# Scatters of a two-block kernel: each of a group's last three pairs is issued when the pair in front of it has landed

## The chip, the cores and the metric

The kernel runs on one core of a Trainium2 chip. Its time is the device time of one execution in microseconds. Three runs of the kernel before took 570.86 (median), 568.62 and 578.88 us. Beside them one execution was profiled; every row below is from that one.

## What is computed

The input x has 16 sequences of 256 tokens with 128 numbers each, 4096 tokens in all, float32. Two blocks follow each other. Each adds to x a product of a sequence mixer and a gate.

```
xn = layernorm(x);  x = x + linear_attention(xn) * silu(moe0(xn))
xn = layernorm(x);  x = x + ttt(xn)              * silu(moe1(xn))
```

- `moe0` has 8 experts with 64 hidden columns. All are computed for all tokens and the two that the gate picks are kept.
- `ttt` is a layer that learns while it runs: in each sequence a matrix W takes one gradient step per token and is then applied. The kernel turns this recurrence into matrix products and the inverse of a triangular matrix in tiles of 128 tokens.
- `moe1` has 8 experts with 512 hidden columns. Each token goes to its two best, weighted by their softmax values over the sum of both.

## The kernel before, in words

**Groups.** The 4096 tokens are worked in 8 groups of 512, each four tiles of 128 rows. A first pass takes every group through block 0, the routing of block 1 and the ttt layer. A second part, the units, works the experts of `moe1` on rows sorted by expert. An end adds the results.

**The order.** Each engine runs a list of steps written out by hand. OPEN0 starts, PERIOD is run once for each of eight further rounds, CLOSE ends the first pass. A step carries a letter for its stage, and LAG (line 65) says how many rounds behind that stage is: in one period PE, DVE, ACT and POOL work on up to five groups at once. Each engine executes its list strictly in order, and semaphores, one for each kind of result, hold it up until an input is there.

**The scatters.** To sort the rows by expert, the kernel writes every token's row twice (once for each chosen expert) to the DRAM tensor `routed`. The rows lie in the tile `send` (two buffers, used by turns), the row numbers in `slot`. A scatter is one indirect DMA that POOL issues: 128 rows of 130 float32, 66.5 KB. Step "send t" issues the pair for tile t (one scatter for each choice), so that a group has four pairs, "send 0" to "send 3", and the run 64 scatters. Each scatter adds 16 to the semaphore `rows_sent` when it has landed.

**What stands behind them on POOL.** In PERIOD POOL has five kinds of steps, in this order: "one", "landed", "copies", and "send 0" to "send 3". So behind the last scatter of a group come, in the next round:

- "one" (line 531): copies the identity into `xinvT`, and signals `one_ready`. It belongs to the same group as the sends in front of it.
- "landed" (line 535): waits until all scatters of the groups so far have landed and passes it on as `rows_landed`, which the DVE waits for before it overwrites a `send` buffer, two groups later.
- "copies" (lines 541 and 543): fills the ids and the second copy of the rows of the next group into the other `send` buffer.

In CLOSE the order is "landed" for group 7, "one" for group 6, "copies" for group 7, "send 0" and "send 1", "one" for group 7, "send 2" and "send 3", and then the wait for all of them (line 570).

**Who waits for "one".** The DVE's step "gram_n" masks the product in psC into `nT` (line 1321), copies it into the identity under a mask (line 1325, waits for `one_ready`) and transposes (line 1328, which signals `xinv0_ready`). Right behind it the DVE has "resid" (line 1296) and "lg1" (lines 1148 and 1149), whose end is the signal `lg1_read`. PE waits for `lg1_read` in the first matmul of "hid0 0" (line 694) and for `xinv0_ready` in "half1" (line 788).

**Who waits for the last scatters.** SyncE writes eight filling blocks once the DVE has made the table of units (line 400), reads the table into registers, and waits for `rows_landed` at 8 groups (line 404) before it loads the first unit (line 410).

Of the kernel before, what the change touches and what calls it, by code (L numbers as in the profile page):

```python
# [57 lines left out]
CHOICES = 2  # L58
# [33 lines left out]
def two_block_kernel(nc, x, W_qkv, W_out, b_out, gate_w, w1_0, b1_0, w2_0, b2_0,  # L92
# [15 lines left out]
    GROUP_SENDS = 16 * CHOICES * TILES  # L108
# [10 lines left out]
    with ctx:  # L119
# [195 lines left out]
        def wait_on(eng, name, value):  # L315
            eng.wait_ge(S[name], value + SEEDED.get(name, 0))
# [125 lines left out]
        def _(pool):  # L442
# [77 lines left out]
            def work(step, g):  # L520
                par = g % 2

                def ready(*names):
                    for n in names:
                        wait_on(pool, n, g + 1)
                    pool.sem_inc(apart, 1)

                if step == "one":

                    ready("kT_ps")  # L530
                    pool.tensor_copy(xinvT[par][:, :, :], ident[:, :].unsqueeze(1).broadcast_to([P, TILES, P])
                                     ).then_inc(S["one_ready"], 1)
                elif step == "landed" and g:

                    pool.wait_ge(S["rows_sent"], g * GROUP_SENDS)
                    pool.sem_inc(S["rows_landed"], 1)
                elif step == "copies":

                    ready("xn1_ready")
                    for c in range(CHOICES):  # L540
                        pool.tensor_copy(send[par][:, c, :, COL_ID:COL_ID + 1].bitcast(I32),
                                         ids[:, c, g * TILES:(g + 1) * TILES].unsqueeze(2))
                    pool.tensor_copy(send[par][:, 1, :, 0:D],
                                     send[par][:, 0, :, 0:D]).then_inc(S["copy_sent"], 1)
                elif step.startswith("send"):
                    t = int(step[4:])
                    if g == 0 and t == 0:
                        pool.wait_ge(ring_given, 1)
                    ready("copy_sent", "weights_ready", "slots_ready")
                    for c in range(CHOICES):  # L550
                        pool.indirect_dma_start(  # L551
                            routed[:, :], bass.IndirectOffsetOnAxis(ap=slot[par][:, c, t:t + 1], axis=0),
                            send[par][:, c, t, :], None).then_inc(S["rows_sent"], 16)
# [14 lines left out]
            def unit_work(what, k=0):  # L568
# [3 lines left out]
                elif what == "out":  # L572
                    send_results(k, k % 2)

            first_pass(pool, work, unit_work)
            send_results(E - 1, 1)
            pool.wait_ge(table_ready, 1)
# [894 lines left out]
```

## Time and profile before

| | us |
|---|---|
| median of three runs | 570.86 |
| fastest and slowest run | 568.62, 578.88 |
| the profiled execution | 568.05 |
| its span | 566.3 |
| PE busy, matmul | 468.6 (83%) |
| PE busy, weight loads | 396.4 (70%) |
| DVE busy | 308.4 (54%) |
| ACT busy | 188.6 (33%) |
| POOL busy | 168.4 (30%) |
| mean granted TensorE clock | 0.933 of full speed |

The span is what the profile covers, and the profiled execution's own time is 1.75 us longer. A busy PE is not a PE at its peak, since matmuls are pipelined. In the profile's cut into 40 slices of 14.2 us, POOL's scatters lie between 86.6 and 353 us, the units between about 360 and 542 us.

### The profile page before, as it was taken

The numbers are of one execution on the slowest core, as the hardware profiler recorded it, in microseconds if no ns is written. First come the engines' busy times: TensorE is split into PE (matmuls) and PEld (weight loads), VectorE is DVE, ScalarE is ACT, GpSimd is POOL, SyncE is SP. The second block draws the span as 40 slices with busy tenths as digits, with TensorE's granted clock in tenths as the row PEclk, the third lists the DMA queues.
The fourth block names the chain that finished last, engine by engine and source line by source line (L and its number), as shares of the span: only waits on it lengthen the run. The fifth ranks groups of instructions, "written<-read, shape, count | busy, mean of one in ns | idle before, by whom it ended". The sixth has DMA issues, their size and how long they took to land.

```text
span 566.3 us, 10211 instructions
## 1 busy us (share of the span) xinstructions
PE 468.6 (83%) x3176; PEld 396.4 (70%) x3176; DVE 308.4 (54%) x1097; ACT 188.6 (33%) x464; POOL 168.4 (30%) x251
## 2 busy tenths in 40 slices
PE   2439495979979969979889899898999989999824
PEld 2326484868868957967768788897888878888701
DVE  6983656686576585774865775232223333333327
ACT  2113233333234324324233121234344444444502
POOL 8500006051060150240421505002444444454420
PEclk9999787988989999989999868699999999999968
DMA  7995001000010010000000103100222222222158
GB/s 202 316 207 73 1 1 38 2 29 9 1 39 1 6 35 1 15 25 2 28 11 6 34 0 113 40 11 29 57 57 67 60 59 63 64 63 62 57 195 268
DMA packets 37140, 33.22 MB, mean 59 GB/s; under 512 B 5348, under 2 KB 29800, under 8 KB 37096
## 3 DMA queue, kind: packets, MB, share of 16 engines
q1 hardware_dynamic: 31920, 23.48, 16.3%
q0 software_dynamic: 4352, 8.99, 4.8%
q8 instruction: 23, 0.38, 0.3%
q10 hardware_dynamic: 824, 0.21, 0.2%
q14 instruction: 21, 0.17, 0.1%
HBM read 17.32 MB, written 15.34 MB: 58 GB/s over the span
## 4 chain that ended last, share of the span: by engine, by line
PE 69%; DVE 11%; issue 8%; ACT 5%; another core or an unknown queue 3%; DMA 2%; ACTq 1%; SPq 0%; DVEq 0%; POOL 0%; POOLq 0%
PE psA L857 12%; PE psB L870 7%; PE psB L694 6%; PE psB L706 5%; PE psC L788 4%; PE psC L802 4%; PE psD L802 3%; PE psD L788 2%; PE psC L751 2%; ACT h1T L1032 2%; PE psA L647 2%; PE psC L757 1%; PE psB L720 1%; PE psB L847 1%
## 5 line engine op out<-in xcount | busy, mean ns | idle before, releaser
L551 POOL DMA_INDIRECT routed<-send,slot x64 | 66.0, 1032 | 194.8 <-DVE send L1250 144.3
L560 POOL DMA_INDIRECT results<-nat,y_to x72 | 70.0, 972 | 119.1 <-DVE nat L1402 104.9
L857 PE MATMUL psA<-xuT,w_all 128*128 128x256 f32 x288 | 73.1, 397 | 9.7 <-issue 4.9
L870 PE MATMUL psB<-w_all,h1T 128*128 128x128 f32 x576 | 70.5, 275 | 0.7 <-issue 0.7
L857 PEld LDWEIGHTS psA<-xuT,w_all 128*128 128x128 f32 x288 | 52.6, 193 | 22.2 <-ACT h1T L1032 13.0
L870 PEld LDWEIGHTS psB<-w_all,h1T 128*128 128x128 f32 x576 | 67.1, 192 | 1.0 <-ACT h1T L1032 0.9
L1032 ACT ACTIVATE h1T<-psA,b1T 128x256 f32<-128x256 f32 x144 | 57.0, 475 | 27.4 <-PE psB L870 15.7
L1374 DVE TENSOR_SCALAR xu<-ring 128x256 f32 (+1 forms) x38 | 11.2, 295 | 76.4 <-DMA ring<-routed 57.3
L694 PE MATMUL psB<-xnT,w_l 128*128 128x512 f32 x64 | 36.3, 650 | 0.0
L1023 ACT ACTIVATE xuT<-psB 128x256 f32<-128x256 f32 x37 | 14.2, 384 | 62.5 <-PE psB L847 56.9
L962 ACT ACTIVATE hg0T<-psB,b1T 128x512 f32<-128x512 f32 x32 | 22.0, 687 | 33.8 <-PE psB L696 33.8
L706 PE MATMUL psB<-w_l,hg0T 128*128 128x128 f32 x256 | 32.9, 281 | 0.0
L706 PEld LDWEIGHTS psB<-w_l,hg0T 128*128 128x128 f32 x256 | 31.1, 192 | 0.3
L712 PE MATMUL psB<-ident,send 128*128 128x128 f32 x32 | 7.4, 376 | 26.8 <-issue 15.5
L788 PE MATMUL psC<-xinv,nT 128*128 128x64 f32 x192 | 27.9, 292 | 1.7 <-ACT crossT L989 1.3
L712 PEld LDWEIGHTS psB<-ident,send 128*128 128x128 f32 x32 | 4.7, 184 | 33.5 <-issue 21.3
L802 PE MATMUL psC<-xinvT,pn 128*128 128x64 f32 x192 | 27.5, 290 | 0.8 <-ACT pn L1007 0.7
L1386 DVE TENSOR_TENSOR nat<-psB,b_all 128x256 f32<-128x256 f32 x36 | 15.2, 423 | 22.7 <-PE psB L870 22.5
L802 PEld LDWEIGHTS psC<-xinvT,pn 128*128 128x128 f32 x192 | 25.9, 209 | 2.3 <-issue 1.9
L788 PEld LDWEIGHTS psC<-xinv,nT 128*128 128x128 f32 x192 | 25.8, 209 | 2.5 <-ACT crossT L989 1.4
L696 PEld LDWEIGHTS psB<-selT,expert_of 128*128 128x128 bf16 x128 | 10.1, 100 | 19.4 <-issue 19.4
L802 PEld LDWEIGHTS psD<-xinvT,pn 128*128 128x128 f32 x128 | 17.0, 204 | 9.3 <-issue 8.7
(235 smaller groups left out, 901.0 us busy)
## 6 DMA issues: line engine op xcount, KB each, us to landing
ring<-routed SPq DMA_DIRECT2D x38, 130.0 KB
w_all<-results SPq DMA_DIRECT2D x16, 256.0 KB, 5.4
routed<-ring SPq DMA_DIRECT2D x24, 130.0 KB, 8.2
w_all<-in_L_ffn_W_dram SPq DMA_DIRECT2D x1, 2048.0 KB, 16.7
out_dram<-x_all SPq DMA_DIRECT2D x8, 256.0 KB, 2.6
results<-nat,y_to POOLq DMA_INDIRECT x72
routed<-fill SPq DMA_DIRECT2D x8, 130.0 KB
routed<-send,slot POOLq DMA_INDIRECT x64
```

Of the source, the lines that this page charges most:

```text
L551: pool.indirect_dma_start(routed[:, :], bass.IndirectOffsetOnAxis(ap=slot[par][:, c, t:t + 1], axis=0), send[par][:, c, t, :], None).then_ ...
L560: pool.indirect_dma_start(results[:, :], bass.IndirectOffsetOnAxis(ap=y_to[:, par, a:a + 1], axis=0), yw[:, par, a, :], None).then_inc(S[f ...
L694: mm(psB[:, j % 2, :], w, xT0[:, :], start=True, stop=False)
L706: mm(o, hg0T[:, j, col(t)], w2_l0[:, j, :], start=(j == 0), stop=False)
L788: last = mm(packed(ps, lv)[:, t], nT[par][:, t, :], blocks(xinv[par], lv, 0)[:, t], start=True, stop=True)
L802: last = mm(packed((psC, psD)[c][:, 1, :], lv)[:, t], pn[c][:, t, :], blocks(xinvT[par], lv, 1)[:, t], start=True, stop=True)
L857: last = mm(psA[:, j // 2, (j % 2) * UNIT:(j % 2 + 1) * UNIT], w1_all[:, e, j * P:(j + 1) * P], xuT[:, :], start=True, stop=True)
L870: last = mm(psB[:, 1, col(a)], h1T[:, k, a * P:(a + 1) * P], w2_all[:, f * JF + k, :], start=(k == 0), stop=(k == JF - 1))
L962: f(hg0T[:, j, :], psB[:, j % 2, :], ACT.Gelu, bias=b1T[:, HT + j:HT + j + 1]).then_inc(S["hg0_ready"], 1)
L1023: f(xuT[:, :], psB[:, 0, 0:UNIT], ACT.Copy).then_inc(S["xuT_ready"], 1)
L1032: f(h1T[:, j, :], psA[:, j // 2, (j % 2) * UNIT:(j % 2 + 1) * UNIT], ACT.Gelu, bias=b1T[:, n:n + 1]).then_inc(S["gelu_ready"], 1)
L1386: v.tensor_tensor(yb[:, :, :], tiles(psB[:, 1, :], HALVES), b2_all[:, f:f + 1, :].broadcast_to([P, HALVES, D]), ALU.add).then_inc(S["yb_re ...
```

## The change

In step "send t" for t of 1, 2 and 3, POOL waits, before it issues the two scatters, until `rows_sent` shows that all scatters of the earlier groups and the t pairs of this group in front have landed. Nothing is added for t of 0, and no instruction is moved from its place.

```diff
@@ -547,6 +547,8 @@
                     if g == 0 and t == 0:
                         pool.wait_ge(ring_given, 1)
                     ready("copy_sent", "weights_ready", "slots_ready")
+                    if t:
+                        pool.wait_ge(S["rows_sent"], g * GROUP_SENDS + 16 * CHOICES * t)
                     for c in range(CHOICES):
                         pool.indirect_dma_start(
                             routed[:, :], bass.IndirectOffsetOnAxis(ap=slot[par][:, c, t:t + 1], axis=0),
```

`GROUP_SENDS` is 16 * CHOICES * TILES = 128, one group's share of the semaphore, and 16 * CHOICES is 32, one pair's.

On POOL one group's stretch reads as follows before (-) and now (+), with the names in brackets being the semaphores that a row waits for; "one" (line 531) and "copies" (lines 541, 543) stand behind the sends:

```order
-L551 DMA routed<-send,slot 34816x130 [waits slots_ready,copy_sent,weights_ready]
-L551 DMA routed<-send,slot 34816x130
-L551 DMA routed<-send,slot 34816x130 [waits slots_ready,copy_sent,weights_ready]
-L551 DMA routed<-send,slot 34816x130
+L553 DMA routed<-send,slot 34816x130 [waits slots_ready,copy_sent,weights_ready]
+L553 DMA routed<-send,slot 34816x130
+L553 DMA routed<-send,slot 34816x130 [waits slots_ready,copy_sent,weights_ready,rows_sent]
+L553 DMA routed<-send,slot 34816x130
+L553 DMA routed<-send,slot 34816x130 [waits slots_ready,copy_sent,weights_ready,rows_sent]
+L553 DMA routed<-send,slot 34816x130
 L531 COPY xinvT<-ident 128x512 [waits kT_ps]
 L541 COPY send<-ids 128x4 [waits rows_sent,xn1_ready]
```

The rows keep their places; the first scatter of the second, third and fourth pair (the last two of them are alike, and "one" follows) has one semaphore more.

On the DVE, which the change leaves as it is, the rows around the wait for "one" are these, in every period:

```order
L1336 COPY_PREDICATED xinvT<-mask_lv,psD 128x16x16 [waits join4_ps]
L1341 STREAM_TRANSPOSE xinv<-xinvT 128x512 [waits xinvT4_ready]
L1321 SCALAR_TENSOR_TENSOR nT<-psC,mask_n 128x512 [waits n_ps]
L1325 COPY_PREDICATED xinvT<-mask_lv,nT 128x256 [waits one_ready,n_ready]
L1328 STREAM_TRANSPOSE xinv<-xinvT 128x512 [waits xinvT0_ready]
L1296 TENSOR_TENSOR res<-psB,cb 128x512 [waits res_ps]
L1148 TENSOR_REDUCE max_lg<-psB 128x4 [waits res_ps]
L1149 TENSOR_TENSOR d_lg<-psB,max_lg 128x32 [waits dve_order]
```

Nothing moved here; the fourth row is the one that waits for POOL.

On PE the rows that wait for those of the DVE are these:

```order
L763 MATMUL psC<-kT 128x128 [waits n_ready]
L764 MATMUL psC<-qT,kT 128x128
L763 MATMUL psC<-kT 128x128
L764 MATMUL psC<-qT,kT 128x128
L694 MATMUL psB<-xnT_0,w_l 128x512 [waits selT_ready,lg1_read,res_ready]
L696 MATMUL psB<-selT,expert_of 128x128 x4
L788 MATMUL psC<-xinv,nT 128x64 [waits xinv0_ready,cross_ready]
```

Nothing moved here either.

## Rows read from the trace of the kernel before

**Rows 1.** The page: the span, and the chain that ended last by engine.

```profile
span 566.3 us, 10211 instructions
PE 69%; DVE 11%; issue 8%; ACT 5%; another core or an unknown queue 3%; DMA 2%; ACTq 1%; SPq 0%; DVEq 0%; POOL 0%; POOLq 0%
```

**Rows 2.** The page, costliest groups: busy, mean ns of one | idle before, what ended it.

```profile
L551 POOL DMA_INDIRECT routed<-send,slot x64 | 66.0, 1032 | 194.8 <-DVE send L1250 144.3
```

**Rows 3.** POOL's timeline, groups 0 and 1: start us, us, ..., [idle before <-releaser].

```profile
86.64 1.21 POOL L551 DMA_INDIRECT routed<-send,slot  x1 [17.64 <-issue]
...
95.89 0.97 POOL L551 DMA_INDIRECT routed<-send,slot  x1 [0.30 <-issue]
...
98.45 0.32 POOL L541 COPY send<-ids 128x4 int32<-128x4 int32 x2 [0.96 <-DMA routed<-send,slot]
...
128.48 0.62 POOL L531 COPY xinvT<-ident 128x512 f32<-128x512 f32 x1
130.21 0.32 POOL L541 COPY send<-ids 128x4 int32<-128x4 int32 x2 [1.11 <-DMA routed<-send,slot]
```

**Rows 4.** DVE's timeline: a release of POOL's copies, and one of its scatters.

```profile
66.41 1.12 DVE L1141 TENSOR_SCALAR send<-x_all,mv,rstd 128x128 f32<-128x128 f32 x4
...
156.46 0.17 DVE L1250 TENSOR_TENSOR send<-top,norm 128x8 f32<-128x8 f32 x1
```

**Rows 5.** POOL's timeline: what those two released, and the end of group 2.

```profile
67.71 0.72 POOL L541 COPY send<-ids 128x4 int32<-128x4 int32 x2 [44.80 <-DVE send L1141]
...
157.45 0.98 POOL L551 DMA_INDIRECT routed<-send,slot  x1 [26.38 <-DVE send L1250]
...
166.52 1.51 POOL L551 DMA_INDIRECT routed<-send,slot  x1 [0.30 <-issue]
169.16 0.61 POOL L531 COPY xinvT<-ident 128x512 f32<-128x512 f32 x1 [1.13 <-remote]
```

**Rows 6.** POOL's timeline, the end of group 6.

```profile
318.53 0.97 POOL L551 DMA_INDIRECT routed<-send,slot  x1 [0.30 <-issue]
322.86 0.61 POOL L531 COPY xinvT<-ident 128x512 f32<-128x512 f32 x1 [3.36 <-DMA routed<-send,slot]
```

**Rows 7.** POOL's timeline: the last scatter of group 7, and the last of all.

```profile
352.01 0.97 POOL L551 DMA_INDIRECT routed<-send,slot  x1 [0.30 <-issue]
...
541.11 0.97 POOL L560 DMA_INDIRECT results<-nat,y_to  x1 [0.30 <-issue]
```

**Rows 8.** SyncE's timeline: the first unit's load, and the first result's.

```profile
358.30 0.40 SPq L410 DMA_DIRECT2D ring<-routed  x1
...
543.43 1.77 SPq L431 DMA_DIRECT2D w_all<-results  x4
```

**Rows 9.** DVE's timeline: the row that waits for "one", in groups 0, 1, 2, 6.

```profile
99.06 0.83 DVE L1325 COPY_PREDICATED xinvT<-mask_lv,nT 128x256 f32<-128x256 int32 x1
...
101.35 0.19 DVE L1149 TENSOR_TENSOR d_lg<-psB,max_lg 128x32 f32<-128x32 f32 x1
...
133.51 0.74 DVE L1325 COPY_PREDICATED xinvT<-mask_lv,nT 128x256 f32<-128x256 int32 x1
...
172.67 0.74 DVE L1325 COPY_PREDICATED xinvT<-mask_lv,nT 128x256 f32<-128x256 int32 x1
...
324.22 0.74 DVE L1325 COPY_PREDICATED xinvT<-mask_lv,nT 128x256 f32<-128x256 int32 x1
324.99 0.71 DVE L1328 STREAM_TRANSPOSE xinv<-xinvT 128x512 f32<-128x512 f32 x1
```

**Rows 10.** PE's timeline: the rows that wait for these, groups 0, 2, 6.

```profile
102.04 1.02 PE L694 MATMUL psB<-xnT,w_l 128*128 128x512 f32 x2
...
177.22 1.08 PE L694 MATMUL psB<-xnT,w_l 128*128 128x512 f32 x2
...
326.81 1.11 PE L788 MATMUL psC<-xinv,nT 128*128 128x64 f32 x8
```

**Rows 11.** Stretches: length, PE busy (count), granted clock, DMA share, GB/s.

```profile
163.00:166.00 3.00, 0.59 (x2) 1.00 0.18 60
166.00:170.00 4.00, 3.31 (x10) 0.57 0.10 33
```

## The prediction

> **What bounds the kernel now.** I read the page first. The chain of waits puts 69% of the span on PE and nothing that shows on POOL [rows 1]; the 64 scatters are 66.0 us of POOL's time, with 194.8 us of idle time in front of them [rows 2]. So POOL's own time costs nothing as long as what is queued behind the scatters is not late. The question is how late it gets, and I went to the timelines: POOL's for the pace of a group and for how long a landing takes, DVE's and PE's for who needs the step "one" behind the scatters and how much room it has, SyncE's for the last group.
>
> **What a group costs now.** A scatter keeps POOL for 0.97 us and the next starts 0.30 us later, landed or not [rows 3, 5, 6]. A group's eight take 95.89 + 0.97 - 86.64 = 10.2 us [rows 3].
>
> **The price of one added wait.** No row shows a scatter that waits for a landing, so it is put together from three.
> - Landing. In group 0 the last scatter ends at 96.86, and the copies, which wait for all to have landed, start at 98.45: 1.59 us. In group 1 it is 130.21 - 128.48 = 1.73 us ("one" starts where the last scatter ends) [rows 3]. Both hold POOL's waking. Copies wake 67.71 - (66.41 + 1.12) = 0.18 us after the DVE releases them [rows 4, 5]. That leaves 1.41 to 1.55, say 1.48 us.
> - Waking. A scatter released by the DVE starts 157.45 - (156.46 + 0.17) = 0.82 us after it, not 0.18 [rows 4, 5]. I take the 0.82, since the new wait stands directly in front of a scatter.
> - The 0.30 us that passed there anyway go off.
>
> 1.48 + 0.82 - 0.30 = 2.0 us for a wait, **6.0 us for a group**, since each has three.
>
> Bounds. Below: at the end of the units POOL's last scatter ends at 542.08 and SyncE starts the next transfer, which needs it landed, at 543.43 [rows 7, 8]; less one waking of 0.18 that is at most 1.17 us of landing, and 5.1 us a group. If a scatter's preparation also ran ahead of its wait, so that it woke in 0.18, it would be 3 * (1.17 + 0.18 - 0.30) = 3.2 us. Above: in group 6 the step behind the landing began 3.36 us after the last scatter [rows 6]; 3 * (3.36 - 0.18 + 0.82 - 0.30) = 11.1 us. I take 6.0, as two of the three landings seen behind a full group agree on it.
>
> The Trainium skill speaks against the change: "DMA: Bandwidth & Descriptors", section "Anatomy of one DMA — SWDGE (gpsimd) path", gives a DMA of POOL a fixed cost of about 2.0 us, mostly the receipt of the write, plus bytes at 436 GB/s. That is an estimate of 2.15 us for 66.5 KB, or 1.18 us behind the 0.97; a group would pay 5.1 us by it. The trace agrees within 0.4 us.
>
> **Group 0: on the path.** "one" would end at 96.86 + 6.0 + 0.62 = 103.5 instead of 97.5. The DVE needs it at 99.06 [rows 9], so L1325 starts 4.5 us late, at 103.6. All that the DVE does behind it moves along, with no idle time between: L1149, whose end PE waits for, ends at 101.54 + 4.5 = 106.1 [rows 9]. PE's L694 stood at 102.04 [rows 10], so PE, which has had no reason to wait there, stands **4.1 us**. After a stop of 3.06 us in a later period (163.6 to 166.65) PE's granted clock went from 2.4 to 1.2 GHz for part of 166 to 170: mean 0.57, with 3.31 us busy [rows 11], worth 0.43 * 3.31 = **1.4 us**. A stop of 4.1 should bring that on too.
>
> **Group 1: hidden.** "one" ends at 129.1 + 6.0 = 135.1, L1325 is 1.7 us late [rows 3, 9]. That is less than the room that the next paragraph finds.
>
> **Groups 2 to 5: just hidden.** The rows of group 2 repeat in 3, 4 and 5, within 0.1 us counted from each group's first scatter. The last scatter ends at 168.03, and is long itself (1.51 for 0.97), and "one" starts only at 169.16 [rows 5] although its operand was there. Part of the 6.0 us is therefore covered. "one" would start at 174.0, end at 174.6, and L1325 start at 174.7 instead of 172.67: 2.0 us late. L1149 ends 2.4 us behind L1325's start, at 177.1; PE's L694 stands at 177.22 [rows 9, 10]. Cost **0**, with 0.1 us to spare, or 0.6 if the long scatter becomes an ordinary one. This is what decides between one per cent and three.
>
> **Group 6: on the path.** "landed" stands ahead of "one" here. The scatters end at 319.50 + 6.0 = 325.5, have landed 1.7 us later, and "one" ends at 327.8, so that L1325 starts at 327.9 instead of 324.22. L1328 ends at 325.70 + 3.7 = 329.4; PE's L788 stood at 326.81 [rows 6, 9, 10]: **2.7 us**. I count no clock here.
>
> **Group 7: hidden.** Two of its waits stand ahead of "send 2" and "send 3", one ahead of "send 1", and "one", which waits for its own operand, leaves a gap ahead of "send 2" anyway. Its last scatter ends at 352.98 and the units' first load, the only one to wait for it, starts at 358.30 [rows 7, 8]. Two waits of 2.0 us and a landing of 1.2 bring it to 358.2 at most, and less as that gap is used too. SyncE's eight filling transfers run beside it and could add some tenths to each landing. Cost 0. The `send` buffers are overwritten two groups later; what waits for that has tens of us. The units have no added wait.
>
> **The sum.** 4.1 + 1.4 + 2.7 = 8.2 us, on the profiled execution's 568.05 (span 566.3): 576.3. The median of the runs is 2.8 us above that execution, the fastest 0.6; I add 1.7 and forecast **578.0 us**.
>
> **Rivals.**
> 1. *The waits are nearly free.* If a wait costs 3.2 / 3 us, group 0 pays 1.3 us, no clock, group 6 nothing: 568.05 + 1.3, about 571 as a median. For it: POOL may prepare behind the wait. Against it: the five starts of scatters behind the DVE's L1250 that I read all come 0.8 us after it, as the one of rows 4 and 5. 14%.
> 2. *Clearly slower: the room of groups 2 to 5 runs out.* From about 7 us a group (2.3 for a wait) each of four periods stops PE as group 0's does. At 7: 5.1 + 1.4, 0.4 to 0.9 for each of four, 0.3 in group 1, 3.7 in group 6, 12 to 14 us, 582 as a median. At 11.1: 9.1, 4.4, four times 4.5, 9.4, and 1.4 of clock for six stops, 49 us, near 619. For it: rows 6, where a landing was twice as long with no transfer of SyncE beside it; and only 0.1 us to spare. Against it: in groups 2 to 5 the copies behind "one" never waited for a landing, so those were under 1.7 us. 25%, nearly all of it below 592.
> 3. *Faster: fewer collisions.* The last scatter of group 2 takes 1.51 us for 0.97 and "one" waits 1.13 us for nothing named [rows 5], while the DVE normalises. Scatters that come later would leave that stretch. Nobody on the path waits for either now, so I see at most 1 us of it, 567 to 570. The skill's "GPSIMD Engine Reference", section "8. Key points", says that POOL and the DVE contend for SBUF interfaces, which fits the long scatter; by that rule the spread-out scatters could as well meet other DVE work. 4%, with 3% for more than 2%.
> 4. *The change does nothing*, since a pair has landed before the next is due. It would need a landing within 0.30 us against 1.4 seen [rows 3]. Below 1%, counted in the first.
>
> The forecast's own case, 3 to 11 us over before, keeps 57%; its range is 572 to 582. The range that holds 8 in 10 is **571 to 591**. About 2% is what a measurement of this kernel can tell from no change, 11.4 us here. Faster by that 0.03; slower 0.26; within 0.71.
>
> **What would show it.** In the changed profile each scatter that opens a second, third or fourth pair has about 2.3 us idle in front of it, released by a DMA; a group takes 16.2 us; L1325 of group 0 waits for "one" 4.5 us and PE's L694 behind it 4.1 us, with the clock down for some 3 us. Group 2's L694 must show no wait, and the first unit's load must still be released by the table. I am wrong if the idle time is below 1.6 us (rival 1) or above 2.6 (rival 2), if PE takes the stop in group 0 without losing it (a later wait swallows it), or if landings beside other transfers are far longer.

## The result

| | before | changed |
|---|---|---|
| median of 10 runs, us | 570.26 | 574.41 |
| fastest and slowest run, us | 567.16, 580.63 | 571.97, 576.74 |
| profiled execution, us | 568.05 | 572.86 |

The changed kernel is slower by a ratio of 1.0087 with a 95% interval of 1.0062 to 1.0113: 3.5 to 6.4 us, where 8.2 were forecast. That is within 2% and clear of the noise. Some executions of a kernel are 1.5% or more longer than its fastest (580.63 above); the ratios leave them out, and one of the profiles below, that of the kernel "wait ahead of the others", is of such an execution.

The page of the changed kernel answers to [rows 1, 2] with these lines (line numbers behind the edit are two higher):

```profile
span 571.1 us, 10211 instructions
PE 61%; DVE 15%; issue 10%; POOL 4%; DMA 4%; ACT 3%; ACTq 2%; SPq 0%; POOLq 0%; DVEq 0%
L553 POOL DMA_INDIRECT routed<-send,slot x64 | 65.0, 1015 | 206.6 <-DVE send L1252 120.6
```

POOL, at 0% of the chain before, holds 4% of it now, and the DMA 4% for 2%. The 3% of "another core or an unknown queue" in [rows 1] are gone; they come back below. The wait totals of POOL (engine, line, released by: us in total, times, longest) show the added waits, and those of SyncE show that the last group's landing did reach the first unit's load, for 0.3 us:

```profile
POOL routed L553 <- DMA routed<-send,slot: 42.2, 23, 2.9
...
SPq L408 <- POOLq L573: 0.3, 1, 0.3
```

23 waits of 1.83 us in the mean; the 24th (group 7, "send 2") lies behind "one" and shows 0.27. POOL's timeline of group 0, where the first scatter starts at 84.22:

```profile
88.65 0.97 POOL L553 DMA_INDIRECT routed<-send,slot  x1 [1.88 <-DMA routed<-send,slot]
...
92.54 0.97 POOL L553 DMA_INDIRECT routed<-send,slot  x1 [1.65 <-DMA routed<-send,slot]
...
96.39 0.97 POOL L553 DMA_INDIRECT routed<-send,slot  x1 [1.61 <-DMA routed<-send,slot]
97.67 0.97 POOL L553 DMA_INDIRECT routed<-send,slot  x1 [0.30 <-issue]
98.63 0.63 POOL L531 COPY xinvT<-ident 128x512 f32<-128x512 f32 x1
100.23 0.32 POOL L541 COPY send<-ids 128x4 int32<-128x4 int32 x2 [0.97 <-DMA routed<-send,slot]
```

The group takes 98.64 - 84.22 = 14.4 us instead of 10.2 [rows 3]. The rows that answer to [rows 9, 10], DVE's in groups 0 and 6 and PE's in 0, 5 and 6:

```profile
99.44 0.73 DVE L1327 COPY_PREDICATED xinvT<-mask_lv,nT 128x256 f32<-128x256 int32 x1 [3.29 <-POOL xinvT L531]
327.95 1.20 DVE L1327 COPY_PREDICATED xinvT<-mask_lv,nT 128x256 f32<-128x256 int32 x1 [2.89 <-POOL xinvT L531]
101.91 2.04 PE L696 MATMUL psB<-xnT,w_l 128*128 128x512 f32 x2 [2.49 <-DVE res L1298]
293.90 1.10 PE L696 MATMUL psB<-xnT,w_l 128*128 128x512 f32 x2 [1.62 <-DVE res L1298]
330.04 1.53 PE L790 MATMUL psC<-xinv,nT 128*128 128x64 f32 x8 [2.16 <-DVE xinv L1330]
```

These are three new stops of PE, 6.3 us in all. The first two are on "hid0 0" and the third is on "half1". A fourth stop was there before and got longer, PE's wait for the rows of "xt1" in group 2 (before, then changed):

```profile
126.83 1.11 PE L712 MATMUL psB<-ident,send 128*128 128x128 f32 x4 [1.34 <-issue]
128.46 0.66 PE L714 MATMUL psB<-ident,send 128*128 128x128 f32 x4 [3.14 <-DVE send L1143]
```

The L696 of group 0 takes 2.04 us for two matmuls where the one of group 5 takes 1.10: the clock is down behind the stop.

**The stretches.** Cut at PE's first row of "xt1" (L712 before, L714 now) of each group, from group 1 to the first result of the units, the two traces read (length, PE busy, granted clock, DMA share, GB/s). Before:

```profile
93.68:126.83 33.15, 30.06 (x200) 0.86 0.06 20
126.83:166.65 39.82, 36.76 (x277) 0.93 0.05 14
166.65:205.56 38.91, 35.83 (x276) 0.96 0.05 15
205.56:244.53 38.97, 34.48 (x276) 1.00 0.05 15
244.53:283.77 39.24, 36.01 (x276) 0.96 0.05 15
283.77:318.31 34.54, 30.90 (x239) 1.00 0.05 17
318.31:381.27 62.96, 59.45 (x392) 0.78 0.14 38
```

Changed:

```profile
91.05:128.46 37.41, 30.03 (x201) 0.90 0.06 17
128.46:167.22 38.76, 35.90 (x276) 0.95 0.05 15
167.22:205.79 38.57, 35.64 (x277) 0.96 0.05 15
205.79:242.96 37.17, 34.25 (x277) 0.98 0.05 16
242.96:284.54 41.58, 38.61 (x277) 0.89 0.04 14
284.54:319.26 34.72, 30.85 (x240) 1.00 0.05 17
319.26:384.81 65.55, 61.37 (x392) 0.77 0.14 38
```

The first stretch, with group 0's "one", has 4.3 us more, and the last, with group 6's, 2.6 more. That much was forecast. Two things were not. Three of the middle stretches got *shorter* (by 1.1, 0.3 and 1.8), and one got 2.3 longer with no stop in it, at a clock of 0.89 for 0.96.

A stretch's idle time is its length less PE's busy time; the time at the lower level (1.2 of 2.4 GHz) is twice the length by what the clock lacks to 1. Half of the latter is taken as what it costs, an estimate that holds where PE is busy all through it. Over the seven stretches the changed kernel has 27.1 us idle against 24.1, and 55.2 us at the lower level against 48.8: 3.0 + 6.4 / 2 = 6.2 us, and the sum of the lengths is 293.8 against 287.6, 6.2 more. The rest of the span differs by -1.4 (-2.6 ahead of these stretches, of which 2.4 lie ahead of the first scatter, and +1.3 behind them), which leaves the 4.8 us between the two profiled executions. The 6.4 us at the lower level are one execution against one; how far this figure scatters is said below the table of the experiments.

### The profile page after: what moved, and what is told of

The parts are those of the page before. It is cut to its first block, busy times and chain, and to the rows that moved or that the text cites. A ratio compares the mean times of both kernels' runs of the same rounds, so it can differ in the third digit from the quotient of the medians.

```text
span 571.1 us, 10211 instructions
## 1 busy us (share of the span) xinstructions
PE 471.6 (83%) x3176; PEld 400.7 (70%) x3176; DVE 304.5 (53%) x1097; ACT 189.9 (33%) x464; POOL 168.2 (29%) x251
## 4 chain that ended last, share of the span: by engine, by line
PE 61%; DVE 15%; issue 10%; POOL 4%; DMA 4%; ACT 3%; ACTq 2%; SPq 0%; POOLq 0%; DVEq 0%
PE psA L859 12%; PE psB L872 8%; PE psB L696 6%; PE psC L790 4%; POOL routed L553 4%; PE psC L804 3%; PE psB L708 3%; PE psD L804 2%; DVE stats L1124 2%; PE psB L849 1%; PE psB L698 1%; ACT h1T L1034 1%; PE psA L649 1%; PE psA L656 1%; PE psD L790 1%
## 5 line engine op out<-in xcount | busy, mean ns | idle before, releaser
L696 PE MATMUL psB<-xnT,w_l 128*128 128x512 f32 x64 | 36.7, 656 | 4.1 <-DVE res L1298 4.1
L1025 ACT ACTIVATE xuT<-psB 128x256 f32<-128x256 f32 x37 | 14.2, 384 | 62.5 <-PE psB L849 53.3
L964 ACT ACTIVATE hg0T<-psB,b1T 128x512 f32<-128x512 f32 x32 | 22.0, 687 | 38.9 <-PE psB L698 38.9
L714 PE MATMUL psB<-ident,send 128*128 128x128 f32 x32 | 7.1, 361 | 27.8 <-DVE send L1143 27.8
L714 PEld LDWEIGHTS psB<-ident,send 128*128 128x128 f32 x32 | 4.5, 179 | 33.8 <-DVE send L1143 33.8
L698 PEld LDWEIGHTS psB<-selT,expert_of 128*128 128x128 bf16 x128 | 10.2, 101 | 19.6 <-issue 19.6
L1343 DVE STREAM_TRANSPOSE xinv<-xinvT 128x512 f32<-128x512 f32 x32 | 22.8, 711 | 1.1
```

The lines of the kernel that those rows point to most:

```text
L696: mm(psB[:, j % 2, :], w, xT0[:, :], start=True, stop=False)
L698: last = mm(psB[:, j % 2, col(t)], expert_of[:, t, j, :], selT[par][:, :], start=False, stop=(t == TILES - 1))
L964: f(hg0T[:, j, :], psB[:, j % 2, :], ACT.Gelu, bias=b1T[:, HT + j:HT + j + 1]).then_inc(S["hg0_ready"], 1)
L1343: v.transpose(xinv[par][:, :, :], xinvT[par][:, :, :]).then_inc(S[f"xinv{lv}_ready"], 1)
```

## The experiments

Theory A is the forecast's: the cost is PE's stops where the DVE waits for a late "one". B: it comes with all eight groups. C, formed after the first four: the time at the lower clock decides as much as the stops. D, formed after the next four: the burst of eight scatters holds up ACT, and a pause in it is a gain. All ratios are against the kernel before, in runs on the same chip. The last three columns are from one profiled execution each, in us over the seven stretches above: their length, PE's idle time, and the time at the lower clock.

| kernel | ratio (95%) | length | PE idle | lower clock |
|---|---|---|---|---|
| before | 1 | 287.6 | 24.1 | 48.8 |
| changed | 1.0087 (1.0062 to 1.0113) | 293.8 | 27.1 | 55.2 |
| waits in group 0 | 1.0147 (1.0111 to 1.0183) | 301.7 | 27.0 | 76.1 |
| waits in group 6 | 1.0070 (1.0037 to 1.0103) | 297.1 | 26.3 | 65.2 |
| waits in 1 to 5 and 7 | 0.9895 (0.9860 to 0.9929) | 283.2 | 24.5 | 36.8 |
| all waits, "one" early | 0.9957 (0.9928 to 0.9986) | 285.9 | 24.8 | 44.5 |
| no waits, "one" early | 0.9978 (0.9948 to 1.0009) | 286.7 | 24.9 | 44.2 |
| wait ahead of the others | 1.0248 (1.0186 to 1.0310) | 308.2 | 34.5 | 75.8 |
| before, PE kept busy | 0.9889 (0.9850 to 0.9928) | 282.4 | 14.4 | 27.4 |
| changed, PE kept busy | 0.9966 (0.9929 to 1.0003) | 284.7 | 15.9 | 30.9 |
| one wait, "send 2" | 0.9938 (0.9909 to 0.9968) | 283.7 | 22.1 | 44.2 |
| one wait, "send 1" | 0.9886 (0.9828 to 0.9943) | 285.1 | 21.6 | 49.4 |
| memset, no wait | 1.0029 (0.9991 to 1.0067) | 290.2 | 25.0 | 51.3 |
| one wait, PE kept busy | 0.9785 (0.9751 to 0.9819) | 279.7 | 12.3 | 26.6 |

In the eleven kernels without added matmuls, length less idle time less half of the lower-clock time is 236 to 240 us, so idle time and clock together account for most of each difference. The last column scatters: six kernels without added matmuls in whose traces PE never stops behind a late "one" (before, both with "one" early, both with one wait, the memset) have 44.2 to 51.3 us in it. The 55.2 of the changed kernel lie little above that, while 76.1, 65.2 and 36.8 lie further off.

### The waits in some groups only

```diff
-                    if t:
+                    if t and g == 0:
```

> The three added waits are kept in group 0 alone. Theory A (the cost is PE's stop in groups 0 and 6, where the DVE waits for a late 'one'): PE stops about 2.5 us at 'hid0 0' of the first period, runs some 4 us at the lower clock behind it, and the kernel is 3 to 4.5 us slower than before (ratio 1.005 to 1.008). Theory B (the cost comes with all eight groups, by slower scatters or in the start of the units): about an eighth of 5 us, ratio 1.000 to 1.002.

```diff
-                    if t:
+                    if t and g == 6:
```

> The three added waits are kept in group 6 alone. Theory A: PE stops about 2.2 us at 'half1' of group 6, its stretch at the lower clock gets longer, and the kernel is 1.5 to 4 us slower than before (ratio 1.003 to 1.007). Theory B: ratio 1.000 to 1.002.

```diff
-                    if t:
+                    if t and g not in (0, 6):
```

> The added waits are kept in groups 1 to 5 and 7, and taken out of 0 and 6. Theory A: L1327 waits up to 2 us for 'one' in these groups but PE does not, or once for 1.6 us; ratio 0.999 to 1.003. Theory B: six eighths of the cost, ratio 1.006 to 1.007.

Measured: 1.0147, 1.0070 and 0.9895. B falls: the two groups of theory A cost, and the six others give 6 us back. But A alone falls too, since it had nothing to say of a gain, and group 0 alone cost 8.4 us where the whole change costs 5.0. In that kernel's trace the stretch of group 0 is 38.75 us, 5.6 over before. Each of the periods behind group 1's, where it is the kernel before instruction for instruction, is still longer, 41.8, 41.4, 41.2 and 36.7 for 38.9, 39.0, 39.2 and 34.5, with 9.2, 6.6, 6.6 and 6.6 us at the lower clock for 3.1, 0, 3.1 and 0. So in this execution time at the lower clock was added in periods that the edit does not touch. It is no feature of this one alone: from the granted clocks of all executions behind the ratio, the kernel has 111 us at the lower clock in the mean over its whole span, and the kernel before 94. The ratio of this run lies above what was expected of it (1.005 to 1.008), and that of the third run below (0.999 to 1.003).

### "one" out of the way

```diff
-LAG = {"S": 0, ...
+LAG = {"O": 2, "S": 0, ...
...
-    "D half4", "C kT", "X xt1", "C qT", "C one", "A ln0", ...
+    "D half4", "C kT", "X xt1", "C qT", "A ln0", ...
...
-    ... "R send 1", "C join3", ...
+    ... "R send 1", "O one", "C join3", ...
...
-    ... "9 sel", "6 one", "5 turn", ...
+    ... "9 sel", "5 turn", ...
```

> All added waits stay, but POOL executes 'one' of a group between 'send 1' and 'send 2' of that group instead of behind its last scatter. Theory A: no DVE row waits for 'one' any more, PE's two stops go, and the cost with them: ratio 0.998 to 1.002 against the kernel before. Theory B: the late landings and the stretched scatters are still there, ratio 1.006 to 1.010.

> The kernel before, without any added wait, with 'one' between 'send 1' and 'send 2' as in the run before. It is the control of that run. Theory A (late 'one' alone): nothing waited for 'one' in the kernel before, so the ratio is 0.998 to 1.002, and the gain of 0.4% of the run with all waits is chance. Theory C (beside the stops, the time that PE spends at 1.2 GHz decides, and every shift of POOL's work changes it): the ratio is off 1 by 0.3% or more on either side, and half of the difference in low-clock time between the two traces accounts for it.

Measured: 0.9957 with all 24 waits, 0.9978 without any. No row of the DVE waits for "one" in either trace. Expected were 0.998 to 1.002 for the first; it came out a little below. With "one" ahead of the second half of the scatters the waits cost nothing that can be measured (0.9986, 0.9956 to 1.0017, for the one kernel against the other, on different chips), which is theory A's half of the story: a late landing, a stretched burst and a pair in flight at a time are free, and the lateness of what is queued behind the burst is what was paid for. The control is 1.0009 at its upper end, so its own gain is not clear of chance.

### Where the wait stands

```diff
+                    if t:
+                        pool.wait_ge(S["rows_sent"], g * GROUP_SENDS + 16 * CHOICES * t)
                     ready("copy_sent", "weights_ready", "slots_ready")
-                    if t:
-                        pool.wait_ge(S["rows_sent"], g * GROUP_SENDS + 16 * CHOICES * t)
```

> The changed kernel with one thing altered: the wait for the landing stands ahead of the three other waits of 'send t' instead of directly in front of the scatter. It asks why an added wait left 1.60 us of idle time and not the 2.3 forecast. If the 0.64 us by which scatters start later than copies is spent between a satisfied first wait and the scatter, the idle time in front of a pair grows to 2.2 to 2.3 us, a group by 1.9 us, L1327 waits about 5 us in group 0, and the ratio is 1.012 to 1.025. If it belongs to the kind of releaser, it stays 1.60 us and the ratio 1.009.

Measured: 1.0248, and POOL's timeline of group 0 has 2.17 to 2.18 us in front of each later pair, for 1.61 to 1.88:

```profile
90.58 0.97 POOL L553 DMA_INDIRECT routed<-send,slot  x1 [2.18 <-DMA routed<-send,slot]
```

So 0.57 us of the 0.82 that I had taken for a scatter's waking are POOL's way through the three waits behind the one that holds it (all satisfied) and the semaphore increment that ends them. Directly in front of the scatter a wait leaves 1.60 us of idle time at least, as it does in front of a copy. This kernel also gives the price curve a second point: 0.57 us more on each wait, 1.7 on a group, cost 1.6% more of the run. L1327 waits 23.8 us in total, and PE stops four times on "hid0 0" (8.7 us, in groups 0, 3, 4 and 5) and 4.3 us on "half1". Rival 2 of the prediction is real, and it starts there. The 24 waits of this kernel are 54.5 us, 2.27 each: that is the price that was forecast for the changed kernel (2.3 of idle time, 6.0 us a group), and at this price the kernel is 14 us slower than before, not 8.2.

### PE kept busy

```diff
                 elif step == "xt1":
+                    for _ in range({0: 5, 1: 5, 2: 1, 3: 3, 4: 3, 5: 3, 6: 3, 7: 2}[g]):
+                        mm(psB[:, 1, :], ident[:, :], w1_l0[:, :, :].rearrange("d e h -> d (e h)"),
+                           start=True, stop=True)
                     ready("xn1_ready")
```

> The kernel before, with matmuls of no use (128x512, result overwritten) ahead of PE's wait for the normalised rows in 'xt1': 5, 5, 1, 3, 3, 3, 3 and 2 for groups 0 to 7, so that PE is busy through its longest stop of each period. Theory C: the low-clock stretches behind these stops (some 20 us from 90 to 290 us) shrink to below 5 us, and the kernel gains 4 to 10 us, ratio 0.983 to 0.993. Theory A alone says nothing of it: 1.000, or above by what the added matmuls run over.

> The changed kernel with the same added matmuls. It takes most of the clock's part out of the comparison: against the run with these matmuls and no waits, theory A expects 4 to 6 us more (two stops of 2 to 2.5 us and a low-clock stretch behind each), all in the stretches of groups 0 and 6, with the four periods between them within 0.3 us. If the cost in the plain kernels was only an accident of the clock, the two are within 2 us.

Measured: 0.9889 and 0.9966. The first is what theory C expected: without any change to the waits, less time at the lower clock is worth 1.1%. The five stretches from group 1's end to group 6's "xt1" (the second to the sixth above) were, before with these matmuls:

```profile
124.52:162.44 37.92, 37.45 (x283) 0.98 0.05 15
162.44:201.35 38.91, 37.06 (x283) 1.00 0.05 15
201.35:240.32 38.97, 37.06 (x282) 1.00 0.05 15
240.32:279.23 38.91, 37.06 (x282) 1.00 0.05 15
279.23:313.81 34.58, 32.63 (x243) 1.00 0.05 17
```

and changed with them:

```profile
128.92:167.85 38.93, 38.47 (x282) 0.96 0.05 15
167.85:205.07 37.22, 36.82 (x283) 1.00 0.05 15
205.07:242.37 37.30, 36.82 (x282) 1.00 0.05 16
242.37:280.21 37.84, 37.01 (x282) 1.00 0.05 17
280.21:313.28 33.07, 32.55 (x243) 1.00 0.05 16
```

With the clock up in both, the clock's part is gone from four of them and something else stands out: with the added waits the periods are 1.7, 1.7, 1.1 and 1.5 us *shorter*. The expectation said within 0.3. The stretch of group 0, not shown, is 37.05 for 32.05 us, and the last is 63.31 for 61.09. From the run lists of these two kernels (same chip, means 567.7 and 563.7) the ratio of the one to the other is 1.0071 (1.0034 to 1.0107), 4 us. PE's stops in this trace are 4.06 us at "hid0 0" of group 0 and 2.57 at "half1" of group 6. With PE kept busy the waits are still not free, so the cost was no mere accident of the clock; what part of the 4 us is clock these two traces do not settle (30.9 for 27.4 us at the lower level, within the scatter named above).

### What the waits give back

The idle 1.9 us of a middle stretch without waits is mostly one row, PE's "join4" waiting for ACT. ("half4" and "join4" are two products in the inverse of the triangular matrix; ACT copies the result of the first, `psD`, into `pn`, which the second reads.) One period of the kernel before shows it (PE, then ACT, then POOL's "one"; in brackets the idle time and its releaser):

```profile
200.60 1.00 PE L788 MATMUL psD<-xinv,nT 128*128 128x64 f32 x8
208.52 1.07 PE L802 MATMUL psD<-xinvT,pn 128*128 128x64 f32 x8 [1.44 <-ACT pn L1007]
207.99 0.38 ACT L1007 ACTIVATE pn<-psD 128x256 f32<-128x256 f32 x1 [6.26 <-remote]
208.17 0.61 POOL L531 COPY xinvT<-ident 128x512 f32<-128x512 f32 x1 [1.22 <-remote]
```

PE's "half4" ends at 201.6, and ACT, which waits for nothing else, is held for 6.3 us at this place, to 1.0 us behind the end of the burst's last scatter. In the wait totals of ACT it is, of those that repeat, the group of the highest mean, five times, in groups 2 to 6. In group 6 the idle time of 5.7 us is mostly another's: "half4" ends there 1.9 us ahead of the copy. Three of the five lie on the chain that ended last (in `--critical`, 6.2 us each from 201.73, 240.71 and 279.93): they are the 3% that [rows 1] gives to "another core or an unknown queue". The group is absent from the changed kernel (second line), where ACT starts the same copy as soon as it is free (third line, ACT's timeline, 0.04 us behind the end of "half4"):

```profile
ACT pn L1007 <- remote: 30.5, 5, 6.3
ACT pn L1009 <- PE psD L790: 24.5, 8, 6.1
201.98 0.38 ACT L1009 ACTIVATE pn<-psD 128x256 f32<-128x256 f32 x1
```

It costs PE time only where the clock is up. In the kernel before PE's "join4" waits 1.44 and 1.37 us in the two middle periods that have no time at the lower clock, and under 0.3 in the two that have 3.1 us of it. Three runs asked what ends it.

```diff
-                    if t:
+                    if t == 2:
```

> One added wait for each group, ahead of 'send 2', instead of three. Theory D: in the kernel before, ACT's 'half4' copy and POOL's 'one' start in groups 2 to 6 only some 6 and 1 us after PE had their operands, and only while POOL issues eight scatters without a break; any pause in the burst ends that. So ACT's wait of 6.2 us is gone in all five groups, a period without low clock takes 37.2 and not 39.0 us, and 'one' is only 1.3 us later, too little to stop PE in groups 0 and 6 (it would need 1.98 and some 3). Ratio 0.985 to 0.993. Without theory D (the gain of the run with waits in the other groups was the clock's chance): 0.997 to 1.003.

```diff
-                    if t:
+                    if t == 1:
```

> One added wait for each group, ahead of 'send 1', so that the pause lies about 2.3 to 3.9 us behind the first scatter's start, before PE has finished the matmul ('half4', about 5.2 us behind it) that ACT waits for; six scatters follow without a break. If any break within the eight is enough, ACT's 6.2 us are gone as in the run with 'send 2'. If the signals are held back until POOL's next pause, they stay, and end about 1 us behind the last scatter, with the ratio at 0.998 to 1.005.

```diff
+        spare = sb("spare", [P, 8])
...
+                    if t == 2:
+                        pool.memset(spare[:, :], 0.0)
                     for c in range(CHOICES):
```

> No added wait; POOL executes one small memset on a tile that nothing reads ahead of 'send 2'. It tells a pause from the kind of instruction: if a compute instruction between the scatters is enough (as 'one' may have been in the run without waits and 'one' early), ACT's 6.2 us are gone and the ratio is 0.985 to 0.995; if POOL has to stand idle, they stay and the ratio is 0.998 to 1.003.

Measured: 0.9938, 0.9886 and 1.0029. The wait totals of ACT have no hold-up in the first two and all five in the third:

```profile
ACT pn L1010 <- remote: 30.7, 5, 6.2
```

The memset kept POOL's burst as it was (0.12 us of work, and the gap between two scatters stayed at 0.30 in sum):

```profile
238.58 0.12 POOL L552 MEMSET spare<- 128x8 f32 x1
238.89 0.97 POOL L554 DMA_INDIRECT routed<-send,slot  x1 [0.18 <-issue]
```

So a pause of POOL is what helps, not another instruction, and 1.6 us are enough at both places tried. The pause need not be a wait for a landing: the control with "one" early has no added wait, stands 1.4 us in front of "one" in each of groups 2 to 5, and its ACT has no wait on "remote" either. Shorter pauses than that, down to none, were not tried.

The rule has no exception in the fourteen traces. From the end of "half4" to ACT's copy pass 6.3 to 6.4 us in groups 2 to 5 and 1.9 to 2.0 in group 6 in each of the 25 bursts without a pause, and at most 0.7 in each of the 45 with one. Where the first pause lies tells more. If it is ahead of "send 1", before PE's "half4" has even run, ACT starts 0.04 us behind it, though in the kernel with this wait alone six scatters follow unbroken. If it is ahead of "send 2" (one wait there, or the control), ACT starts 0.7 us late, 1.0 us behind the end of the fourth scatter, just as it starts 1.0 us behind the eighth where there is no pause. So after four unbroken scatters ACT is held too, until the pause lets it go; after two and a pause it is not held. That signals are always held until POOL's next pause, which the second of these expectations asked, is refuted.

The ratio with "send 2" lies just outside the 0.985 to 0.993 that were expected. In these two traces "one" of group 0 starts 1.8 to 2.0 us later behind the group's first scatter than before and the DVE waits 0.8 us at this row, "one" of group 6 is no later than before, and PE stops for neither.

### Both together

The edit is the one wait ahead of "send 1" and the matmuls of the kernel "before, PE kept busy".

> One added wait for each group ahead of 'send 1', and the matmuls of no use that keep PE busy ahead of 'xt1', together. If ACT's held-up copies and the low clock are two separate costs, both gains are there: against the run with the matmuls alone (ratio 0.989) the periods of groups 2 to 6 take 37.2 instead of 38.9 us, five times 1.5 us or so, ratio 0.973 to 0.982. If the one wait only gained by moving the clock's low stretches, nothing is left to gain with PE kept busy: 0.986 to 0.992.

Measured: 557.37 us in the median, 0.9785 (0.9751 to 0.9819), the fastest kernel of this study, and faster than both the kernel before and the changed one. Its middle stretches are 37.5, 37.3, 37.4 and 33.4 us. Against the kernel before with the same matmuls it is at 0.9889 (0.9853 to 0.9926), from the two run lists, taken on different chips; against the single wait alone at 0.9896. The two gains add up (0.9886 times 0.9889 is 0.9776), and so they are two. In its trace PE still stops 2.0 us at "hid0 0" of group 0; a kernel without the wait in that group was not tried.

## Why the prediction was right, and where it was not

The direction, the range and the two places were right: slower, by less than 2%, at "hid0 0" of group 0 and "half1" of group 6. That the sum came as near to the measured 5.0 us as it did is in part luck. Measured alone, the waits of group 0 cost 8.4 us (forecast 4.1 + 1.4), those of group 6 cost 4.0 (forecast 2.7), and those of the other six gained 6.0 (forecast 0): two costs too small, against a gain that was not foreseen (together 6.4). And at the forecast's own price of a wait, in the run with the wait ahead of the others, the kernel was 14 us slower.

- **A scatter's pace** stayed 0.97 + 0.30. Right.
- **The price of one added wait** was mis-sized. Forecast 2.0 us more (2.3 of idle time), measured 1.83 of idle time in the mean and 1.60 at least, so 1.5 more; 4.6 us a group instead of 6.0. The landing of 1.4 to 1.6 was right. The failing term is the waking of 0.82, which I read from scatters that had three waits and an increment ahead of them. A wait directly in front wakes like a copy, in 0.2. My lower bounds (3.2 and 5.1) hold it, and the idle time below 1.6 us that I had named as the sign of rival 1 was nearly met. The fixed cost that the Trainium skill gives in "DMA: Bandwidth & Descriptors" ("Anatomy of one DMA — SWDGE (gpsimd) path") made it an estimate of 5.1, nearer than mine, though with the same 0.82 in it.
- **Group 0.** L1327 waited 3.29 us (forecast 4.5), PE 2.49 (forecast 4.1). Both follow from the smaller price: 3 * 1.4 = 4.2 us on POOL. The lower clock behind the stop came, with a granted clock of 0.59 over 101.91 to 105.90, which is 3.3 us at the lower level, where some 3 were forecast.
- **Group 1**: L1327 waited 1.55 (forecast 1.7) and PE did not stop at "hid0 0". Right, but it does stop 1.8 us longer at the "xt1" that follows (1.34 before, 3.14 now), which no term of the sum had.
- **Groups 2 to 5**: L1327 waited 0.79, 2.13, 0 and 2.61 us; PE stopped once, 1.62 us in group 5, where one landing was long. The forecast of 0 was right three times in four, and the fourth is the term of rival 2. The row was to start 2.0 us late; counted from each group's first scatter it starts 0.2, 0.2, 0.6 and 0.8 us later than before, and the rest of its waits is the DVE reaching it sooner. The room itself was over-read: at 5.9 us a group, in the run with the wait ahead of the others, PE stops in three of these four groups (1.24, 1.12 and 2.59 us), where the prediction had 0.1 us to spare at 6.0.
- **Group 6**: L1327 2.89 (forecast 3.7), PE 2.16 (forecast 2.7). **Group 7**: 0.3 us on SyncE, forecast 0.
- **The clock** was mis-sized: forecast 1.4 us behind group 0's stop, measured 3.2 over the pass in the profiled pair, and not where it was forecast. The stretch of group 0's stop has less time at 1.2 GHz than before (7.5 us for 9.3), since a low piece that before began at 121.8 us is missing; the period of group 4, with no stop in it, has 9.1 us for 3.1, and the last stretch 30.2 for 27.7.
- **Missing: the gain.** The prediction looked at who waits on POOL, and never asked who held ACT. ACT's 30.5 us behind "remote" stood in the trace of before, 3% of the chain in [rows 1] were the same waits, and so did its trace on POOL, "one" waiting 1.13 us for nothing named [rows 5], which I put down to contention and worth at most 1 us in rival 3. It was worth 1.1 to 1.7 us for each of four periods with the clock up. In the profiled pair the terms are: new stops 6.3 us (for 6.8 forecast), "xt1" of group 2 +1.8, "join4" -3.0, a wait of PE for ACT's `crossT` in group 7 -1.3 (354.74 before, none now), small ones -0.8, which is the 3.0 us of idle time; the clock +3.2; outside the stretches -1.4. That makes 4.8.

Rival 1, waits nearly free, is refuted as such, though "one" early makes it true. Rival 2 is confirmed as a mechanism by the run with 2.2 us in front of a pair: 1.0248. The changed kernel stayed below it by 0.57 us for each wait. Rival 3 saw that there could be a gain and where its trace on POOL stood; it put it at 1 us at most, looked for it in the scatters and not in ACT, and the whole change came out slower.

**What stays open.** Why unbroken scatters hold ACT and POOL, and from how many on. In groups 2 to 5 both start 0.2 and 0.4 us after the DVE ends its "normalise" row (246.70 in one period), which is some 1 us behind the burst, with PE's signals some 5 us old. In group 6 ACT goes on in the middle of the burst (at 316.49, and the burst ends at 319.50), so there it is not a pause that lets it go. Groups 0 and 1 do not show it with the same burst. No run changed the DVE's rows or the number of scatters in a burst. That the kernel with waits outside groups 0 and 6 gains just by this and the clock is read from its trace (four periods of PE waits on ACT gone, 36.8 us at 1.2 GHz for 48.8), not proved apart.

## What to carry to other kernels

Price an added wait by what is queued behind it on its engine and by who needs that, then look for room. Here three waits of 1.5 us stopped PE for 2 to 2.5 us in the two groups without room, for 1.6 in one other where a landing was long, and in the other five not at this place; moving one copy of 0.6 us ahead of them made them free. Place a wait directly in front of the instruction that it guards, behind the ones that are long satisfied: 0.57 us each time. Before you call an engine's idle time free, look at who released it: a wait on "remote" or on nothing named, repeated each period with the same length, is a stall to be found, and a single pause of 1.6 us in POOL's burst removed this one. And test the room at the forecast's own price: a sum can come out near with the price and the room both off.

## What was not expected of the hardware

- **ACT is held beside an unbroken burst.** With eight scatters at 1.27 us each ACT stood idle for 6.2 to 6.3 us in four of eight groups and for 1.9 in a fifth, with its operand ready. A pause of 1.6 us ahead of "send 1" ended it, one ahead of "send 2" left 0.7 us of it; a memset of 0.12 us changed nothing.
- **A landing is late by one piece.** Most waits of the changed kernel are 1.60 to 1.66 us, but six are 1.96 to 2.87. The longest, in group 6 of the changed kernel, reads in quarters of a microsecond (length, POOL busy, granted clock, DMA share, GB/s):

```profile
320.50:320.75 0.25, 0.00 (x0) 0.50 0.29 66
320.75:321.00 0.25, 0.00 (x0) 0.50 0.00 0
321.00:321.25 0.25, 0.00 (x0) 0.50 0.74 250
321.25:321.50 0.25, 0.00 (x0) 0.50 0.02 0
321.50:321.75 0.25, 0.00 (x0) 0.50 0.00 0
321.75:322.00 0.25, 0.00 (x0) 0.50 0.11 17
```

  250 GB/s in 0.25 us is 62.5 KB, a scatter less one sixteenth. The missing 4 KB come 0.7 us later, which is about half of what this wait is over the least of 1.60. They come behind 16.5 KB of something else at 320.5, the size of one packet of the instruction queue (23 packets, 0.38 MB on the page). POOL goes on only after that piece. In the trace's DMA records the packet of the instruction queue starts at 320.71 and takes 1.17 us, and the late piece starts at 321.87. The 3.36 us of [rows 6] have the same three parts, with the packet at 320.55 for 0.88 us and the late piece at 321.42. In both the piece starts when the packet ends; that the packet is the cause is argued from this and was not tried.
- **Clock and period.** With a stop added in one period, the time at 1.2 GHz changed in periods that were otherwise untouched (the run with waits in group 0: 6.6 us in each of three later ones, for 0 to 3.1). Keeping PE busy through its longest stop took the low stretches out of four of five periods and gave 1.1% of the kernel.
